# One block fewer in the last pair of each expert stage, and the last experts loaded earlier by TensorE

### What is the reference?

```python
x = x + 0.5 * moe(layernorm(x))      # expert stage 0
x = x + attention(layernorm(x))
x = x + 0.5 * moe(layernorm(x))      # expert stage 1
x = x + 0.5 * ffn1(layernorm(x))     # ... then attention and ffn1 of layer 1

def moe(x):                          # 8 experts, the best 2 for each token
    top_vals, top_idx = top_k(x @ gate_w.T + gate_b, 2)
    routing = softmax(top_vals)
    for e in range(8):
        h = x @ w1[e].T + b1[e]      # 256 -> 512
        y = h[:, 0::2] * sigmoid(1.702 * h[:, 0::2]) * (h[:, 1::2] + 1.0)
        ye = y @ w2[e].T + b2[e]     # 256 -> 256
        out = out + ye * (sum of routing where top_idx == e)
```

### Which lines change?

The last pair holds one block instead of two: every operation and every count of a semaphore that deals with a pair goes by `size(j)` or `landed(j, slots)`. The tables of the routing keep 40 columns. TensorE also reads the experts of the last two pairs into registers ahead of `turn_y` of the last pair, and `second` of these two pairs takes them from there.

```diff
 NB = 2 * -(-((2 * TOKENS + E * (P - 1)) // P) // 2)
-PAIRS = NB // 2
+LIVE = (2 * TOKENS + E * (P - 1)) // P
+PAIRS = -(-LIVE // 2)
+ODD = 2 * PAIRS - LIVE
...
+def size(j):
+
+    return 2 - ODD if j == PAIRS - 1 else 2
+
+
+def landed(j, slots):
+
+    return 16 * sum(size(m) for m in range(j % slots, j + 1, slots))
...
-            for s in range(2):
-                sp.wait_ge(scattered[s], 16 * PAIRS)
+            for j in range(PAIRS - 2, PAIRS):
+                sp.wait_ge(scattered[j % 2], landed(j, 2))
...
             def scatter(j):
                 pool.wait_ge(out_done, j + 1)
-                for i in range(2):
+                for i in range(size(j)):
...
             def turn(j):
-                pe.wait_ge(gathered[j % AHEAD], 32 * (j // AHEAD + 1))
-                for i in range(2):
+                pe.wait_ge(gathered[j % AHEAD], landed(j, AHEAD))
+                for i in range(size(j)):
...
             def first(j):
-                mine = [expert(2 * j + i) for i in range(2)]
+                mine = [expert(2 * j + i) for i in range(size(j))]
...
-            def second(j):
-                mine = [expert(2 * j + i) for i in range(2)]
+            def second(j, mine=None):
+                mine = mine or [expert(2 * j + i) for i in range(size(j))]
                 pe.wait_ge(ylo_done, j + 1)
                 if j:
                     pe.wait_ge(out_done, j)
-                for i in range(2):
+                for i in range(size(j)):
...
+                if j == PAIRS:
+                    loaded = [[expert(2 * m + i) for i in range(size(m))] for m in (PAIRS - 2, PAIRS - 1)]
                 if 1 <= j <= PAIRS:
                     turn_y(j - 1)
-                if j >= 2:
+                if j >= PAIRS:
+                    second(j - 2, loaded[j - PAIRS])
+                elif j >= 2:
                     second(j - 2)
```

More of the change, by code:

```diff
@@ L531, in experts_stage @@
         h_bank = lambda j, i: g.ps[:, 2 * (j % 2) + i, :]
-        h_part = lambda j, half: g.ps[:, 2 * (j % 2):2 * (j % 2) + 2, :].rearrange(
+        h_part = lambda j, half: g.ps[:, 2 * (j % 2):2 * (j % 2) + size(j), :].rearrange(
             "p i (c h f) -> p i c h f", c=IC, h=2)[:, :, :, half, :]
-        x_bank = lambda j: g.ps[:, 4 + j % 2, :]
+        x_bank = lambda j: g.ps[:, 4 + j % 2, 0:size(j) * KC * P]
         Y_BANK, O_BANK = g.ps[:, 6, :], g.ps[:, 7, :]
+        y_bank = lambda j: g.ps[:, 6, 0:size(j) * IC * P]
+        o_bank = lambda j: g.ps[:, 7, 0:size(j) * D]
         sem.clear_finished()
@@ L856, in high_x @@
                     act.wait_ge(h_ready, j - 1)
-                nc.scalar.activation(xb[0][:, j % 2, :, :, :], x_bank(j), ACT.Copy).then_inc(xhi_done, 1)
+                nc.scalar.activation(xb[0][:, j % 2, 0:size(j), :, :], x_bank(j), ACT.Copy).then_inc(xhi_done, 1)
             def sigmoid(j):
@@ L862, in sigmoid @@
                     act.wait_ge(gate_done, j)
-                nc.scalar.activation(sig[:, :, :, :], h_part(j, 0), ACT.Sigmoid, scale=1.702).then_inc(sig_done, 1)
+                nc.scalar.activation(sig[:, 0:size(j), :, :], h_part(j, 0), ACT.Sigmoid, scale=1.702).then_inc(sig_done, 1)
             def high_y(j):
@@ L868, in high_y @@
                     act.wait_ge(o_ready, j - 1)
-                nc.scalar.activation(yb[0][:, j % 2, :, :, :], Y_BANK, ACT.Copy).then_inc(yhi_done, 1)
+                nc.scalar.activation(yb[0][:, j % 2, 0:size(j), :, :], y_bank(j), ACT.Copy).then_inc(yhi_done, 1)
             def out(j):
@@ L873, in out @@
                 if j >= 2:
-                    act.wait_ge(scattered[j % 2], 32 * (j // 2))
-                nc.scalar.activation(made[:, j % 2, :, :], O_BANK, ACT.Copy).then_inc(out_done, 1)
+                    act.wait_ge(scattered[j % 2], landed(j - 2, 2))
+                nc.scalar.activation(made[:, j % 2, 0:size(j), :], o_bank(j), ACT.Copy).then_inc(out_done, 1)
             def high_later(j):
@@ L1065, in low_x @@
                 dve.wait_ge(xhi_done, j + 1)
-                nc.vector.tensor_tensor(xb[1][:, j % 2, :, :, :].rearrange("p i k s -> p (i k s)"), x_bank(j),
-                                        f32(xb[0][:, j % 2, :, :, :]).rearrange("p i k s -> p (i k s)"),
+                nc.vector.tensor_tensor(xb[1][:, j % 2, 0:size(j), :, :].rearrange("p i k s -> p (i k s)"), x_bank(j),
+                                        f32(xb[0][:, j % 2, 0:size(j), :, :]).rearrange("p i k s -> p (i k s)"),
                                         ALU.subtract).then_inc(xlo_done, 1)
@@ L1073, in gate @@
                     dve.wait_ge(y_done, j - 1)
-                nc.vector.tensor_tensor(gated[:, j % 2, :, :, :], h_part(j, 0), sig[:, :, :, :], ALU.mult) \
+                nc.vector.tensor_tensor(gated[:, j % 2, 0:size(j), :, :], h_part(j, 0), sig[:, 0:size(j), :, :], ALU.mult) \
                     .then_inc(gate_done, 1)
@@ L1080, in product @@
                     dve.wait_ge(y_turned, j - 1)
-                nc.vector.scalar_tensor_tensor(out=y[:, j % 2, :, :, :], in0=h_part(j, 1), scalar=1.0,
-                                               in1=gated[:, j % 2, :, :, :], op0=ALU.add, op1=ALU.mult).then_inc(y_done, 1)
+                nc.vector.scalar_tensor_tensor(out=y[:, j % 2, 0:size(j), :, :], in0=h_part(j, 1), scalar=1.0,
+                                               in1=gated[:, j % 2, 0:size(j), :, :], op0=ALU.add, op1=ALU.mult).then_inc(y_done, 1)
             def low_y(j):
                 dve.wait_ge(yhi_done, j + 1)
-                nc.vector.tensor_tensor(yb[1][:, j % 2, :, :, :].rearrange("p i c s -> p (i c s)"), Y_BANK,
-                                        f32(yb[0][:, j % 2, :, :, :]).rearrange("p i c s -> p (i c s)"),
+                nc.vector.tensor_tensor(yb[1][:, j % 2, 0:size(j), :, :].rearrange("p i c s -> p (i c s)"), y_bank(j),
+                                        f32(yb[0][:, j % 2, 0:size(j), :, :]).rearrange("p i c s -> p (i c s)"),
                                         ALU.subtract).then_inc(ylo_done, 1)
```

### Where does the old version spend its time?

How to read it: one execution, slowest core, us unless ns; L and a number is a source line. 1 busy time by engine, 2 the same in 40 slices (tenths; PEclk the granted TensorE clock), 3 DMA queues, 4 the chain that set the end, 5 groups by cost and what they waited for, 6 DMA issues and landing times. The chain is left out here.

```text
span 1131.1 us, 18293 instructions
## 1 busy us (share of the span) xinstructions
PE 1024.6 (91%) x6327; PEld 840.4 (74%) x6327; DVE 731.8 (65%) x1755; ACT 449.0 (40%) x768; POOL 431.6 (38%) x473
## 2 busy tenths in 40 slices
PE   4889995879999989978999988999988998899997
PEld 3778885756566655568878887888877987788886
DVE  7935443898798886647544446766648978466654
ACT  4324332327576754624343322223335543232222
POOL 3046663237372721213466531000139987300000
PEclk9689999888899997997999998999998999999999
DMA  9124432400000010119442251000010120000000
GB/s 334 42 70 145 154 108 81 133 0 2 2 2 20 2 39 20 39 47 356 161 170 94 76 185 45 1 1 1 1 75 1 38 39 0 1 1 20 19 19 19
DMA packets 39371, 72.49 MB, mean 64 GB/s; under 512 B 10674, under 2 KB 28146, under 8 KB 39028
## 3 DMA queue, kind: packets, MB, share of 16 engines
q1 hardware_dynamic: 29492, 48.25, 12.8%
q0 software_dynamic: 7680, 20.98, 5.7%
q10 hardware_dynamic: 2112, 2.10, 0.5%
HBM read 47.04 MB, written 24.13 MB: 63 GB/s over the span
## 5 line engine op out<-in xcount | busy, mean ns | idle before, releaser
L2178 PE MATMUL ps<-xt,w 128*128 128x512 f32 x768 | 191.3, 399 | 4.1 <-PEq L421 2.7
L2178 PEld LDWEIGHTS ps<-xt,w 128*128 128x128 f32 x768 | 142.4, 191 | 33.6 <-DVE xt L175 4.5
L1854 DVE CUSTOM_DVE_ANT_0 ps<-ps,att_mask 128x128 f32<-128x128 f32 (+3 forms) x256 | 119.2, 517 | 27.9 <-PE ps L1403 27.8
L748 PE MATMUL ps<-moe_w,moe_narrow_xb 128*128 x480 | 127.6, 402 | 0.0
L2272 DVE TENSOR_TENSOR had_gated<-ps,had_sig 128x512 f32<-128x512 f32 x64 | 44.3, 692 | 109.1 <-ACT had_sig L2231 109.1
L1711 ACT ACTIVATE att_early_probs<-ps 128x384 f32<-128x384 f32 (+1 forms) x192 | 91.2, 528 | 52.8 <-PE ps L1418 52.0
L141 POOL TENSOR_TENSOR var_eps<-bn,eps 128x4 f32<-128x4 f32 x24 | 6.6, 277 | 275.9 <-DVE bn L104 260.6
L2231 ACT ACTIVATE had_sig<-ps 128x512 f32<-128x512 f32 x64 | 38.3, 599 | 185.3 <-PE ps L2178 185.3
L652 POOL DMA_INDIRECT made_rows<-moe_units_made,moe_index x80 | 80.4, 1005 | 78.5 <-ACT moe_units_made L875 66.0
L646 POOL DMA_INDIRECT moe_xs<-xn_rows,moe_index x80 | 79.5, 993 | 77.5 <-DVE moe_index L1047 44.1
L748 PEld LDWEIGHTS ps<-moe_w,moe_narrow_xb 128*128 128x128 f32 x480 | 92.1, 192 | 20.3
(11 more groups left out here) (289 smaller groups left out, 2233.3 us busy)
## 6 DMA issues: line engine op xcount, KB each, us to landing
moe_w<-in_moe SPq DMA_DIRECT2D x16, 768.0 KB, 8.2
back<-made_rows SPq DMA_DIRECT2D x14, 512.0 KB, 6.7
x<-x_turned SPq DMA_DIRECT2D x8, 512.0 KB, 8.8
low_weights<-moe_w SPq DMA_DIRECT2D x4, 768.0 KB, 3.6
moe_w<-low_weights SPq DMA_DIRECT2D x4, 768.0 KB, 15.7
x<-in_x SPq DMA_DIRECT2D x4, 512.0 KB, 5.6
xn_rows<-moe_wide_xn SPq DMA_DIRECT2D x4, 512.0 KB, 10.5
moe_narrow_later<-in_w SPq DMA_DIRECT2D x4, 512.0 KB, 3.8
```

Source lines behind the costliest of these rows:

```text
L748: last = nc.tensor.matmul(h_bank(j, i), xb[a][:, j % 2, i, k, :], weight(c), start=False, stop=(k == KC - 1 and c == 1))
L1854: last = nc.vector.tensor_tensor_reduce(g.ps[:, a, col:col + n], g.ps[:, a, col:col + n], mask[:, SEQ - n:SEQ], -1.0, 3.0e38, ALU.add, ALU ...
L2178: last = nc.tensor.matmul(g.ps[:, bank(n, half), :], w[a][:, k, c * P:(c + 1) * P], xt[low][:, b % 2, k, :], start=(k == 0 and q == 0), st ...
```

### What were the times without the change?

| | |
|---|---|
| time, median of 3 | 1126.46 us (1125.7 to 1127.02) |
| profiled execution, its own time | 1132.85 us |
| its span | 1131.1 us |
| TensorE matmul (PE) busy | 1024.6 us, 91% |
| TensorE weight load (PEld) busy | 840.4 us, 74% |
| VectorE (DVE) busy | 731.8 us, 65% |
| ScalarE (ACT) busy | 449.0 us, 40% |
| GpSimd (POOL) busy | 431.6 us, 38% |
| PE busy in the 121 us from 540 to 661 us (expert stage 1) | 115.31 us, granted clock 0.99 |

### What was expected?

TensorE was taken to set the pace in both expert stages, the last scatters to hold up what follows. Savings of 4.6 us a stage (3.6 with loads in sight) gave 9.2 or 7.2 us off 1126.46; forecast 1117.8 us, range 1115.8 to 1120.2.

### Did it help?

The kernel needs nearly the same time, 0.48% less.

Over seven runs each, the changed kernel took 1122.16 us (median; 1121.12 to 1125.81) and the kernel before 1127.13 us (1125.7 to 1133.04). That is 4.97 us less; the ratio is 0.9952 with a 95% interval of 0.9932 to 0.9971. The forecast was 8.7 us less, and 1122.16 us lies above its range of 1115.8 to 1120.2 us.

What follows compares the result with a forecast made beforehand.

Steps and rivals of the forecast that it cites:

- The first product of the dropped block takes 1.64 us of TensorE.: Tail of each expert stage: the removed padding block's first product, from 650.64 to 652.28, saves 1.64 us of TensorE.
- Its transposes of x take 0.30 us.: TensorE, each expert stage: the removed block's two transposes of x save 0.30 us, half of a 0.60 us group.
- The scatters on GpSimd end the stage, and one of 1.27 us goes.: End of each stage: GpSimd issues scatters one after another; one issue, 0.97 us plus 0.30 us before it, is saved.
- The early load lets the second product of pair 18 start 1.4 us sooner, and most loads hide behind running matmuls.: Tail of each stage: register reads leave the gap before that product, which starts at 655.17 instead of 656.72; 1.4 us estimated.
- a gap of the loads' own: TensorE, each stage: the three early loads show up as idle time, losing about 1.0 us; stage saving 3.6 us.
- What the tail loses reaches the end, once for each stage.: Behind both stages: the next stage waits for the last scatters' rows, so 4.6 us saved per stage shortens the program.
- the way to 1128 us: Strongest contrary case: loads ahead of y's transposes and a lower clock outweigh the saving; no separate chance given.

### Why was the prediction wrong about the size?

The direction was right, the size not: 8.7 us were forecast and 4.97 us measured (1127.13 to 1122.16 us, ratio 0.9952, interval 0.9932 to 0.9971). The main cause of the gain is the missing block, whose first product took 1.63 us and whose scatter took 1.27 us of each stage's end. The main cause of the shortfall is that TensorE's reads of the expert numbers, moved forward, did not hide: they cost about 1.5 us against the forecast in each of two stages. The second cause is 2.25 us given back behind the second stage.

Three terms are used below. The tail of a stage is the time from the start of the first product of block 38 (blocks and pairs are counted from 0, so pair 19 is the last, and block 38 is its first block before and its only one after) to the end of the last scatter's issue.
- **"The first product of the dropped block takes 1.64 us of TensorE."** Right: from the start of block 38's product to the transposes behind it, 3.26 us became 1.63 us.
- **"Its transposes of x take 0.30 us."** About right: from the start of block 37's first product to that of block 38 it took 4.16 us before and 3.92 us after, 0.24 us less. (The 0.60 us it was halved from stand in a row of the transposes of y, four of the same size.)
- **"The scatters on GpSimd end the stage, and one of 1.27 us goes."** Right, a little more: from the start of pair 18's second product to the last scatter's end, 7.80 us became 6.31 us, 1.49 us less.
- **"The early load lets the second product of pair 18 start 1.4 us sooner, and most loads hide behind running matmuls."** This is the step that failed, by 1.5 us a stage; the forecast had named a gap of the loads' own as a way to lose about 1.0 us, and held it for the less likely one. The product started 4.54 us after the transposes of y of pair 18 where it had been 4.44 us. In the trace one read takes the sequencer 0.6 us or somewhat more, and what is in sight is what does not fit before the end of the matmuls ahead of it. The reads of pair 17 begin at 641.6 us, just behind VectorE's low part (641.41 us), for which the transposes of y ahead of them wait; under the first products of a full pair they had left no gap, and with half a pair they stand out by 0.39 us. The sequencer then begins the three early reads 0.8 us before the matmuls ahead of them end, and they take 2.2 us, so 1.48 us of TensorE are idle. With the early load taken out of the 39-block kernel the product started at 3.75 us and each tail was 0.75 us shorter. Added to the 40-block kernel alone it let the product start at 3.89 us in place of 4.44, and each tail was 0.6 us shorter. With all five experts read in the middle of the stage the product started at 3.01 us and each tail was 1.5 us shorter: that is the 1.4 us of the forecast, had the reads been hidden.
- **"What the tail loses reaches the end, once for each stage."** This failed too, for the second stage. The stretch behind it took 18.73 to 18.97 us in three traces of kernels with 40 blocks and 21.29 and 20.90 us in two of the changed kernel, 2.25 us more in the mean. 1.5 us of it is a later read-back (VectorE's combine starts 8.17 and 8.04 us after the last scatter's issue in place of 6.59): the second read-back issue took 1.23 us (1.06 in the second trace) in place of 0.43, and from the first issue to the combine the data came at 255 and 246 GB/s in place of 280. The other 0.75 us is TensorE's clock: its transposes behind the read-back took 1.97 and 1.70 us in place of 1.09.

The clock first as the rows have it (windows of the changed kernel: us, PE busy, granted clock, DMA share, GB/s):

```profile
665.70:669.40 3.70, 0.00 (x0) 0.79 0.72 269
669.40:671.50 2.10, 1.97 (x8) 0.50 0.00 0
```

TensorE sat idle for 3.80 us and did its transposes at half clock, 1.2 GHz; in the kernel before, after 2.85 us idle, it did them at 1.00, 2.4 GHz. The Trainium skill, "TensorE: Matmul & The Clock Gate", Part 1, says that the array's clock goes down to 1.2 GHz when the engine has been idle; this trace agrees, 1.97 against 1.09 us for the same eight matmuls.

The late read-back goes with the place of TensorE's code. Dropping the blocks takes 100 instructions out of it, and one 16 KB packet of its instruction queue then arrives 0.1 us before the first read-back, where it had come 3.8 us before. With 198 waits on a semaphore that has long been reached put in to move the code back (100 instructions), and all work unchanged, the packet came 2.8 us ahead, the second read-back issue took 0.43 us again, and the stretch behind the second stage fell from 21.29 and 20.90 to 18.58 us. In all ten traces of this case the two go together: in the four with the packet at most 0.23 us ahead of the first read-back its second issue took 0.94 to 1.24 us, in the six with 2.77 us or more 0.43 us. The Trainium skill, "Runtime: NRT & Kernel Launch", Instruction fetch mechanics, says that an engine's instructions come in blocks of 16 KiB, 256 instructions, over a DMA queue of its own, and that crossing a block is mostly hidden. The size agrees here (55 packets, 0.90 MB), and TensorE itself agrees too: its run of 128 matmuls, within which the packet came, took 15.51 us before and after. What grew was a DMA issue of SyncE. How one packet slows an issue, and the transfers for some us after it, was not isolated, and a packet does not do so everywhere: of 89 gathers and scatters in the ten traces that had one within them, 84 took their usual time. A 40th scatter added to the changed kernel took 2.54 us where the others take 0.97, with a packet within it; whether the packet or the VectorE operation running beside it held it up is not shown.

The sum, from the traces: 1.63 + 0.24 - 0.10 + 1.49 = 3.26 us for each stage's end, 6.5 us for two; less 2.25 us behind the second stage; plus 0.7 us behind the first (18.18 us in the mean of two traces against 18.88 in the mean of three with 40 blocks). That gives 5.0 us, where the runs measured 4.97 us, and 4.3 us by the ratio when repeated. That the two agree so closely is luck: the attention between the stages is left out of the sum, and it took between 322.65 and 327.82 us in the ten traces. The 0.7 us has no test of its own. In the three traces with 40 blocks, and in none with 39, a packet came together with the eighth read-back issue behind the first stage, and that issue took 1.03 to 1.39 us in place of 0.51, which may be part of it; but one 39-block trace without such a hit also had 19.40 us there. The forecast had named the loads in sight and a lower clock behind the tail as the way to 1128 us, given little weight; both came, in a milder form.

What stays open is the total. With both repairs (loads in the middle, code put back) the tails are 4.5 us shorter than before in each stage and the stretch behind the second is 18.36 us, yet the kernel took 1123.75 us, 0.9968 (0.9946 to 0.9989) of the kernel before. The waits had their price: 20.96 us behind the first stage, where the kernels with 40 blocks have 18.88 us in the mean. Tails 9.0 us shorter in all, 0.5 us less behind the second stage and 2.1 us more behind the first would make 7.4 us; the ratio gives 3.6 us (1.2 to 6.1). Attention took 327.19 us in that trace, at a granted clock of 0.88, where the shortest was 322.65 us at 0.92; whether the edits bring the lower clock or it is scatter was not settled.

### What carries over to other kernels?

Before register reads are moved, look how far the sequencer is ahead of the matmuls at the new place: here a wait just ahead and half the matmul work to hide behind turned hidden reads into 1.48 us of idle engine. Two edits that each look like a gain need not add: the early load gained 0.6 us a stage with a full last pair and lost 0.75 us with half a pair. When a shortened stage is followed by a wait for DMA, check the stretch behind it as well, for the instruction queue's packets (here one 0.1 us ahead of a read-back) and for the granted clock after the longer idle time (here 0.50 after 3.80 us).

### What had not been expected

- Removing TensorE instructions slowed a DMA issued by another engine's queue: one issue took 1.23 us in place of 0.43, and the read-backs were issued over 10.87 us in place of 9.28.
- Waits that are long satisfied are not free: 198 of them at the end of the first stage moved TensorE's next start onto its own sequencer (10.91 us idle by PEq), and the stretch from the last scatter to the next stage's first product grew from 18.2 to 21.0 us.
- With 40 blocks and the early load added alone, the four reads began at 645.9 us, 1.5 us before the matmuls ahead of them ended at 647.4; with 39 blocks the three began only 0.8 us ahead.
